# Softmax sums of an attention stage: fifteen tiles added on GpSimd in place of eleven, and the second sum batch at step 2

## The diff under test

GpSimd adds the first halves of steps 0 to 14, not of 0 to 10. The second sum batch has 9 tiles and the 3 parts where it had 13 and the 3 parts, and stands at step 2 of the next head, not at step 0. The query projection leaves step 2 free and is spread anew over steps 1 and 3 to 7; its norm is taken at step 11, not at 10. On VectorE the evacuation of the queries stands ahead of the first two scalings. The ring of exponentials has 13 buffers, not 11.

```diff
-POOL_T = [(j, 0) for j in range(11)]
+POOL_T = [(j, 0) for j in range(15)]
-BATCH = ([(j, 1) for j in range(8)], [(j, 1) for j in range(8, 11)] + [(j, i) for j in range(11, 16) for i in range(2)])
+BATCH = ([(j, 1) for j in range(8)], [(j, 1) for j in range(8, 15)] + [(15, 0), (15, 1)])
...
-                NPT, NXB = 11, 6
+                NPT, NXB = 13, 6
...
                             sums(n - 1)
-                            scale(n - 1, 0)
-                            scale(n - 1, 1)
                         if b + 1 < NQ:
                             qout(n + NH, psF)
                         if n:
+                            scale(n - 1, 0)
+                            scale(n - 1, 1)
                             scale(n - 1, 2)
                             scale(n - 1, 3)
...
-                    QSTEP = {1: (0,), 2: (1, 2), 3: (3,), 4: (4,), 5: (5,), 6: (6,), 7: (7,)}
+                    QSTEP = {1: (0,), 3: (1, 2), 4: (3,), 5: (4,), 6: (5, 6), 7: (7,)}
...
-                        if j == 10 and n + NH < NQ * NH:
+                        if j == 11 and n + NH < NQ * NH:
                             E.wait_ge(q_ok, n + NH + 1)
                             qnorm(n + NH, psF)
...
-                        if j == 0 and n:
+                        if j == 2 and n:
                             batch(n - 1, 1)
```

## The computation

```python
x = x + attn_a(layernorm(x))      # the change is in here
x = x + ffn(layernorm(x))
x = x + attn_b(layernorm(x))
x = x + ffn(layernorm(x))

def attn_a(x, proj_q, proj_k, proj_v, proj_o):
    Q = einsum('bnd,hdk->bhnk', x, proj_q)      # 8 heads of 128
    K = einsum('bmd,dk->bmk', x, proj_k)
    V = einsum('bmd,dv->bmv', x, proj_v)
    weights = softmax(einsum('bhnk,bmk->bhnm', Q, K), axis=-1)
    O = einsum('bhnm,bmv->bhnv', weights, V)
    return einsum('bhnv,hdv->bnd', O, proj_o)
```

## The kernel as it stood

| | before |
|---|---|
| timed, median of 2 runs | 4251.8 us (3978.86 and 4524.74) |
| profiled execution | 3879.8 us, span 3878.2 us |
| granted TensorE clock, mean of each core | 0.985 |
| busy of the span: TensorE, VectorE, ScalarE, GpSimd | 95%, 50%, 44%, 30% |
| busy from 700 to 900 us (attention) | TensorE 196.55, VectorE 133.79, ScalarE 176.28, GpSimd 130.14 us |
| one exponential, 128 x 1024 | 1113 ns |
| one add on GpSimd, 128 x 512 | 1156 ns |
| one reciprocal on VectorE, 32 x 512 | 3341 ns |
| sum batch of 16 matmuls in head at 707 us | first starts at 707.05 us, VectorE copies the sums from 708.29 us |

### Profiler output for the unedited kernel

The page is one execution under the profiler, slowest core; times in us unless marked ns, Lnnn a source line. Parts: engine busy times, 40 slices in busy tenths (PEclk is TensorE's granted clock), DMA queues, the critical chain, the costliest instruction groups (busy, mean ns, idle before and its releaser), DMA issues.

```text
span 3878.2 us, 57896 instructions; the slowest of 8 cores (3867.2 to 3878.2 us)
## 1 busy us (share of the span) xinstructions
PE 3684.4 (95%) x17748; PEld 1618.3 (42%) x18104; DVE 1958.5 (50%) x2886; ACT 1689.2 (44%) x1873; POOL 1147.3 (30%) x1353
## 2 busy tenths in 40 slices
PE   3699999999999968999999899999999999999999
PEld 1333444444444323444444444444444444444444
DVE  4466666666666652222222225565656556565541
ACT  4498888888888842111221121222313131222220
POOL 0366666666666631211111111110101010110111
PEclk8899999999999989999999999999999999999999
DMA  9411313130000126887777766656767675666675
GB/s 223 108 34 28 72 34 72 34 71 34 18 34 12 39 86 186 249 236 207 216 228 228 200 192 183 179 179 167 210 173 217 189 200 174 176 182 170 198 218 155
DMA packets 328553, 563.23 MB, mean 145 GB/s; under 512 B 186816, under 2 KB 186816, under 8 KB 325696
## 3 DMA queue, kind: packets, MB, share of 16 engines
q0 software_dynamic: 90176, 332.97, 31.1%
q1 hardware_dynamic: 238080, 226.54, 20.8%
HBM read 480.78 MB, written 85.98 MB: 146 GB/s over the span
## 4 chain that ended last, share of the span: by engine, by line
PE 60%; DMA 1%; DVE 1%; issue 1%; ACT 0%; SPq 0%; DVEq 0%; ACTq 0%
PE psG L1205 17%; PE psU L1205 17%; PE psG L1225 8%; PE psU L1225 8%; PE psX L1257 6%; PE psX L1244 3%; PE psX L1274 1%; DMA xb<-x2s 0%; PE psX L1284 0%; PE psX L1277 0%; DMA xb<-x1s 0%; DMA x2s<-xr 0%; DVE keys L1009 0%; DVE xr L951 0%; DVE sc L995 0%
## 5 line engine op out<-in xcount | busy, mean ns | idle before, releaser
L514 ACT ACTIVATE PT<-psL,negc 128x1024 bf16<-128x1024 f32 x745 | 805.9, 1113 | 99.1 <-PE psL L587 95.5
L1205 PE MATMUL psG<-lnT,wr 128*128 128x512 bf16 x3010 | 723.6, 380 | 46.8 <-DMA lnT<-xn 31.1
L1205 PE MATMUL psU<-lnT,wr 128*128 128x512 bf16 x3011 | 721.8, 380 | 3.2
L1051 DVE SCALAR_TENSOR_TENSOR hact<-psU,gb 128x512 bf16<-128x512 f32 x384 | 265.5, 691 | 786.7 <-ACT gb L1154 786.7
L914 POOL DMA_DIRECT2D wr<-wgu x384 | 203.6, 530 | 1534.7 <-PE psU L1205 918.3
L1154 ACT ACTIVATE gb<-psG 128x512 bf16<-128x512 f32 x384 | 229.3, 597 | 971.2 <-PE psU L1205 971.0
L587 PE MATMUL psL<-Q_all,K_fm 128*128 128x512 bf16 x1983 | 596.2, 379 | 27.9 <-ACT PT L514 14.2
L274 POOL TENSOR_TENSOR xa<-xa,PT 128x512 f32<-128x512 f32 x420 | 485.4, 1156 | 81.5 <-ACT PT L514 33.0
L1205 PEld LDWEIGHTS psG<-lnT,wr 128*128 128x128 bf16 x3072 | 299.9, 98 | 411.3 <-issue 54.2
L1205 PEld LDWEIGHTS psU<-lnT,wr 128*128 128x128 bf16 x3072 | 301.2, 98 | 364.5 <-issue 3.6
L602 PE MATMUL psO<-PT,Vt 128*128 128x512 bf16 x1447 | 434.5, 379 | 2.3
(11 more groups left out here) (164 smaller groups left out, 4004.2 us busy)
## 6 DMA issues: line engine op xcount, KB each, us to landing
wr<-wgu POOLq DMA_DIRECT2D x384, 512.0 KB, 4.9
wr<-wd POOLq DMA_DIRECT2D x192, 512.0 KB, 4.8
xa<-x SPq DMA_DIRECT2D x64, 512.0 KB, 6.7
xb<-x2s SPq DMA_DIRECT2D x64, 512.0 KB, 10.4
x1s<-xa SPq DMA_DIRECT2D x32, 512.0 KB, 3.2
xb<-x1s SPq DMA_DIRECT2D x32, 512.0 KB, 12.6
xr<-x1s SPq DMA_DIRECT2D x64, 256.0 KB, 9.0
x2s<-xr SPq DMA_DIRECT2D x64, 256.0 KB, 5.8
```

Of the source, the lines that this page charges most:

```text
L514: E.activation(PT[e % NPT][:, :], psL[e % 2][:, :], AF.Exp, bias=negc[b % 2][:, :], scale=1.0).then_inc(exp_ok, 1)
L1051: E.scalar_tensor_tensor(hact[:, hc * 512:(hc + 1) * 512], psU[k % 2][:, :], S127, gb[k % 2][:, :], ALU.mult, ALU.mult).then_inc(h_ok, 1)
L1205: i = E.matmul(ps[:, :], wr[m % NWR][:, o + c * 128:o + c * 128 + 128], lnT[:, c * 512:(c + 1) * 512], start=(c == 0), stop=(c == 7))
```

## Forecast, written ahead of the run

A loop from GpSimd's last add through VectorE and TensorE back to GpSimd was to bound: 21.9 us a head against 19.65, 106 us in heads 9 to 55, 15 to 19 in the first eight; 3880 + 125 = 4005 us, range 3920 to 4090.

## On the chip

The edit cost 7.5% of the run time.

The changed kernel takes 4189.86 us (median of 11 runs, lowest 4183.2), the kernel before 3972.53 us in its 10 runs (lowest 3892.93). Both medians contain runs in which the cores of a die were slowed, so the ratio is taken over undisturbed runs alone: **1.0752, 95% interval 1.0736 to 1.0767**, 7.5% slower. The profiled execution has a span of 4185.6 us against 3878.2.

The account below looks back on a forecast made before the run.

Parts of the forecast that it names:

- The split at 2.7 us with its hand-over: On VectorE, after GpSimd's last add releases it: the split takes 0.16 + (723.93 - 721.38) = 2.7 us of the loop.
- From TensorE's restart to the copy of the sums, 1.2 + 1.05 us: After the residual add frees the bank: step 2's sum batch starts 1.2 us later, the sums can be copied 1.05 after that.
- The loop of 21.9 us: GpSimd's last add, split, residual add, TensorE's steps 1 and 2, queries, square, six adds: 21.9 us a head against 19.65.
- The first eight heads at some 20.2 us: Heads without the residual step: loop some 20.2 us where less work bounded them at about 18.3; 15 to 19 us more.
- The last eight "change little": The last eight heads of the attention have no squares and were to change little.
- The way back to GpSimd, by the square of the queries alone: GpSimd's square waits for the evacuated queries, 0.2 and 1.0 us; then come the adds of tiles 9 to 14, 7.66.
- The rest of the change at no cost: Later sum batch and new order: no cost term in the forecast; the theory for the eleven-tile run had them at nothing.
- Four sum tiles fewer, 0.25 us a head: On TensorE, one round of four concurrent matmuls less: by work alone 0.25 us less a head, 16 us in 64 heads.

## Review

### Why the kernel got slower, and where the forecast went wrong

**The main cause is a closed loop, and the forecast had it.** GpSimd's last add of a head releases VectorE's split; the residual add stands behind the split in VectorE's program; TensorE's query projection at step 1 of the next head waits for that add; and GpSimd's later adds wait for what TensorE then produces (the logits whose exponentials GpSimd adds from step 4 on, and the queries to be squared). With eleven tiles the last add ended early enough for the loop to have slack. Four more adds, 1.30 us each, used it up. What shows it: with all fourteen adds left on GpSimd but the split waiting for only the first ten (so that the denominators lacked four of their 32 tiles), the kernel took 3929.21 us, ratio 1.012 to the kernel before instead of 1.075, with GpSimd busier than in the slow kernel (518 of 600 us against 423). With the tile count alone put back to eleven it took 3917.31 us, ratio 1.009. Away from the block borders (the last head of each block of eight), a head takes 20.0 us in either, and 25.5 in the changed kernel.

**The size was wrong: 4005 us was forecast with 4090 as the upper end, and the time was 4190.** Direction and mechanism held; two terms of the sum, taken from the kernel before, were too small: the split's duration, which GpSimd's adds now stretch, and the stretch from TensorE's restart to the copy of the sums, which now runs at half the clock. Four kernels give their prices, in us per head, as the mean of heads 9 to 54 away from the block borders (the forecast's figure is 21.9):

| | TensorE idle in its wait | matmuls of zeros in the wait |
|---|---|---|
| adds beside the split | 25.5 (the changed kernel) | 24.2 |
| GpSimd held until the split is done | 22.5 | 21.9 |

The terms one by one:

- *The split at 2.7 us with its hand-over.* This is the term that cost most: 3.0 us a head by the first column, 2.3 by the second. The forecast took the duration of the four operations from a stretch in which GpSimd was idle. Once the adds run to the end of a head, the next head's adds begin beside the split, and three of its operations went from 0.69, 0.43 and 0.69 us to 1.47, 1.19 and 1.45 in one head (around 824 us): 2.3 us more, in the loop. When GpSimd was held back until the split was done, the operations returned to 0.69, 0.43 and 0.69, and the kernel took 4061.9 us (ratio 1.047 instead of 1.075); a part of that is the clock, since TensorE's waits became shorter too. The rows show the cost on operations whose inputs all lie in SBUF; the residual add, which reads one input from PSUM, stayed at 0.68 us beside an add of GpSimd in the kernel whose split waited for ten adds only. The Trainium skill, page "SBUF — State Buffer", section "Who interferes with whom", says that VectorE instructions with two SBUF inputs contend with GpSimd instructions that read SBUF, that those in a 2-port mode, which casts can enter, contend with GpSimd too, and that one with at most one SBUF input outside those modes doesn't. By that rule, the trace agrees.
- *From TensorE's restart to the copy of the sums, 1.2 + 1.05 us.* It took 833.71 - 829.83 = 3.9 us, with the granted clock at 0.50, 1.2 GHz, over the 4.7 us that followed TensorE's wait of 4.3 us. With matmuls of zeros put into that wait the clock stayed at 1.00 and the same distance was 817.35 - 815.11 = 2.2 us, the forecast's figure. That is worth 1.3 us a head away from the block borders, and 0.6 on top of the held GpSimd. The whole time shows less of it, because at the block borders, where there was hardly a wait, the matmuls are added work: the ratio went from 1.075 to 1.071 (4162.28 us), and from 1.047 to 1.043 (4051.67 us) with GpSimd held, and in both pairs the intervals touch. The Trainium skill, page "TensorE: Matmul & The Clock Gate", section "What's actually happening", calls the throttled state the default that activity releases; the fill agrees as far as it goes, for with activity in the wait the clock didn't fall.
- *The loop of 21.9 us.* With both disturbances removed most heads of this part took 21.8 to 22.3 us. The hold that kept the two engines apart has a round of 21.8 us of its own, so this alone doesn't confirm the sum. With the matmuls of zeros and no hold, heads took 24.2 us with a split of about 4.9 us in place of 2.55; less that difference it is 21.8 to 21.9, an estimate from these figures, and the other terms together agree with it.
- *The first eight heads at some 20.2 us.* They took 23.6 (18.8 before, forecast 18.3): the same slow split, and a wait of 2.9 to 3.6 us for it at the sum batch. *The last eight "change little".* They took 20.2 us against 18.8: the batch waits for the split there too, which the forecast overlooked.
- *The way back to GpSimd, by the square of the queries alone.* The forecast let GpSimd's square wait for the evacuated queries. In the slow kernel that wait was mostly tied with another: GpSimd waited for the exponentials behind the delayed step 2 (4.26 and 2.07 us in one head), and for the queries only four times, 2.1 us in all, from 600 to 1200 us. With the clock kept up, GpSimd stood idle 0.64 us before the square, and the square started 0.26 us after the queries were evacuated.
- *The rest of the change at no cost.* With the tile count put back to eleven, the kernel still lost 0.9%, 0.6 us per head. Which of the moves costs it stays open.
- *Four sum tiles fewer, 0.25 us a head.* No gain of it is seen: in the slow kernel TensorE waited for VectorE instead, and with the split released early the heads took 20.0 us with four tiles fewer in the batch, as they did with eleven tiles on GpSimd and the full batch.

By the lengths of the heads the loss is 257 us in the 47 middle heads (forecast 106), 38 in the first eight (15 to 19) and 11 in the last eight (none).

### What to carry to other kernels

When work moves to an engine with idle time, first ask who waits for its last item and what is ordered behind that waiter: GpSimd stood idle a third of the attention by the averages (busy 130.14 of 200 us), yet lengthening its chain by 5.2 us closed a loop through three engines. Once a loop is found, durations from the old schedule may be too short: ask for each link which engine will now work beside it, and what the clock does behind each new TensorE wait. A loop can be told from a load in one run: keep the work and let the consumer wait for less of it.

### What the runs showed of the hardware

- VectorE's casts and adds between SBUF tiles took 0.43 and 0.69 us beside an idle GpSimd, 1.19 to 1.40 and 1.46 beside its float32 adds. GpSimd paid little: two adds took 2.71 us in place of 2.45. VectorE's reads from PSUM (0.68 for the residual add and for the copy of the sums, 2.27 for three adds) kept their times beside such adds, and so did the reciprocal of one SBUF tile (3.34).
- Waits of TensorE of some 2 us can be followed by a slow stretch. In the kernel with GpSimd held, one of 2.40 us was followed by 3 us at a granted clock of 0.53, one of 1.53 us by 1.00, and of the 25 waits from 1.99 to 2.10 us 18 by 0.52 to 0.72 and 7 by 1.00.
- A wait that keeps two engines apart can pay: holding GpSimd for the 2.9 us of the split and its hand-overs made the changed kernel 2.7% faster.
